# Attention and hop stage of a four-layer graph kernel: the work of one turn put in another order on all engines

**Profiler page.** How to read it: one execution, slowest core, us unless ns; L and a number is a source line. 1 busy time by engine, 2 the same in 40 slices (tenths; PEclk the granted TensorE clock), 3 DMA queues, 4 the chain that set the end, 5 groups by cost and what they waited for, 6 DMA issues and landing times.

```text
span 1838.7 us, 32150 instructions
## 1 busy us (share of the span) xinstructions
PE 1786.4 (97%) x8984; PEld 1497.1 (81%) x8984; DVE 1486.3 (81%) x4338; ACT 934.7 (51%) x2075; POOL 741.0 (40%) x815
## 2 busy tenths in 40 slices
PE   6999999999999999999999999999999999999994
PEld 6998989987678888887888877678888888888883
DVE  5878888787478888888888877588888888888886
ACT  5777878776344444444444444344444444444442
POOL 5989899897122322223322222122222332222221
PEclk9999999999999999999999999999999999999997
DMA  2333323336346766766666676266676666676644
GB/s 98 104 114 118 121 103 125 114 118 197 93 115 160 168 167 159 167 169 158 156 167 165 164 164 162 79 165 172 157 165 178 154 156 169 164 168 160 176 136 136
DMA packets 440865, 270.21 MB, mean 147 GB/s; under 512 B 288368, under 2 KB 362864, under 8 KB 440816
## 3 DMA queue, kind: packets, MB, share of 16 engines
q1 hardware_dynamic: 440816, 269.63, 55.8%
HBM read 168.83 MB, written 100.73 MB: 147 GB/s over the span
## 4 chain that ended last, share of the span: by engine, by line
PE 53%; issue 9%; DVE 6%; DMA 2%; POOL 2%; ACT 1%; SPq 1%; POOLq 0%; ACTq 0%; DVEq 0%
PE l_ring L1518 21%; PE l_ring L1560 12%; PE wide L1597 10%; PE l_ring L1564 10%; DMA half_blocks<-l_turned 1%; POOL l_xT L1086 1%; DVE l_turned L1371 1%; DMA l_halfT<-half_blocks 1%; PE l_ring L1543 1%; POOL l_rstd L1074 1%; DVE l_uT L1237 1%; DVE l_half L1391 0%; DVE l_stats L1312 0%; DVE l_t_l L1445 0%; SPq L987 0%
## 5 line engine op out<-in xcount | busy, mean ns | idle before, releaser
L1081 POOL TENSOR_TENSOR l_kT<-l_kT 128x512 fp32r<-128x512 f32 x64 | 82.9, 1295 | 697.9 <-ACT l_kT L1154 697.9
L1518 PE MATMUL l_ring<-l_wvo,l_xT 128*128 128x512 f32 x1536 | 358.7, 389 | 0.1
L1518 PEld LDWEIGHTS l_ring<-l_wvo,l_xT 128*128 128x128 f32 x1536 | 288.2, 188 | 60.4 <-DVE l_v L1237 0.6
L1118 ACT ACTIVATE l_uT<-l_ring 128x512 fp32r<-128x512 f32 x256 | 151.7, 596 | 275.8 <-PE l_ring L1564 275.8
L1597 PE MATMUL wide<-l_uT,l_xT 128*128 128x512 f32 x1024 | 237.3, 389 | 0.0
L1597 PEld LDWEIGHTS wide<-l_uT,l_xT 128*128 128x128 f32 x1024 | 192.2, 188 | 40.0
L1237 DVE TENSOR_TENSOR l_uT<-l_ring,l_uT 128x512 fp32r<-128x512 f32 x256 | 168.4, 677 | 69.1 <-ACT l_uT L1118 64.6
L1518 PE MATMUL l_ring<-l_v,l_kT 128*128 128x512 f32 x768 | 187.2, 393 | 15.4 <-issue 14.4
L690 PE MATMUL wide<-a_y,a_e 128*128 128x258 f32 x1536 | 193.7, 285 | 0.4 <-POOL a_e L329 0.4
L690 PEld LDWEIGHTS wide<-a_y,a_e 128*128 128x128 f32 x1536 | 189.2, 191 | 0.7 <-POOL a_e L329 0.6
L1518 PEld LDWEIGHTS l_ring<-l_v,l_kT 128*128 128x128 f32 x768 | 145.6, 190 | 46.9 <-issue 14.8
(11 more groups left out here) (144 smaller groups left out, 3278.7 us busy)
## 6 DMA issues: line engine op xcount, KB each, us to landing
l_x_tr<-out_x SPq DMA_DIRECT2D x128, 256.0 KB, 4.6
half_blocks<-l_turned SPq DMA_DIRECT2D x256, 128.0 KB, 3.0
l_halfT<-half_blocks SPq DMA_DIRECT2D x64, 512.0 KB, 4.7
l_s<-out_x SPq DMA_DIRECT2D x32, 1024.0 KB, 5.8
out_x<-l_s SPq DMA_DIRECT2D x64, 512.0 KB, 5.5
a_x_in<-in_x SPq DMA_DIRECT2D x32, 512.0 KB, 3.3
a_x_res<-in_x SPq DMA_DIRECT2D x32, 512.0 KB, 4.1
out_x<-a_yout SPq DMA_DIRECT2D x32, 512.0 KB, 2.8
```

What stands on the lines that cost most here:

```text
L1081: nc.gpsimd.tensor_tensor(lo, kT[:, b].rearrange("p q x t -> p x q t"), hi.bitcast(F32), ALU.subtract).then_inc(kT_ready, 1)
L1118: nc.scalar.activation(target(name, par)[HI], ring[:, order.bank(name)], ACT.Copy).then_inc(hi_ready, 1)
L1518: ins = nc.tensor.matmul(ring[:, bank], lhs(l, k), rhs(r, k), start=(n == 0), stop=(n == 3 * len(ks) - 1))
```

**Starting point.**

| what | before |
|---|---|
| time, median of 3 runs | 1837.62 us (1836.16 to 1844.17) |
| profiled execution, its own time | 1840.5 us |
| span of the profiled execution | 1838.7 us |
| PE busy | 1786.4 us, 97% |
| DVE busy | 1486.3 us, 81% |
| ACT busy | 934.7 us, 51% |
| POOL busy | 741.0 us, 40% |

**Reference program.**

```python
def _L0_gnn_ref(x, wq, wk, wm, bm):
    q = jnp.einsum('c,bcn->bn', wq, x)
    k = jnp.einsum('c,bcn->bn', wk, x)
    scores = q[:, None, :] + k[:, :, None]
    scores = jnp.where(scores > 0, scores, NEG_SLOPE * scores)
    att = jax.nn.softmax(scores, axis=-1)
    agg = jnp.einsum('bcn,bmn->bcm', x, att)
    out = jnp.einsum('oc,bcm->bom', wm, agg) + bm[None, :, None]
    return jax.nn.relu(out)
...
    W = support * kernel
    out = jnp.einsum('bnf,nm->bmf', x, W)
    out = out + bias
    return out
...
x = _layernorm(x + _L0_gnn_ref(x, L0_gnn_wq, L0_gnn_wk, adj, L0_gnn_bm), axis=-1)
x = _layernorm(x + _L1_gnn_ref(x, adj, adj, L1_gnn_bias), axis=-1)
x = _layernorm(x + _L2_gnn_ref(x, adj, ...), axis=-1)
x = _layernorm(x + _L3_gnn_ref(x, adj, ...), axis=-1)
```

**Change tried.** Each engine keeps its operations and does them in another order. Before a turn only the first attention chunk of its batch has been prepared on ACT and POOL (three of the four before), and the first two on DVE (four before); the rest is prepared within the turn. TensorE spreads `q` behind the third attention chunk instead of the second, and runs the first half of the hop straight behind the attention, ahead of `spread_k`. The hop waits for its operands chunk by chunk. On POOL `split_x` waits for the low halves of the hop operand on DVE and stands ahead of the second norm's scalars. ACT's `s0_high` of the second chunk and `second_norm` of the first go elsewhere, and `hop_out` waits for one chunk of the output at a time.

```diff
@@ -354,29 +354,28 @@
                 nc.gpsimd.tensor_tensor(nmr[:], nmean[:], rstd[:, 1], ALU.mult).then_inc(ln_step, 1)
 
             def turn(n, par, before, earlier, earliest, coming, later):
-                e_low(n, par, 3)
-                if before:
+                for c in range(1, NN):
+                    e_low(n, par, c)
+                if before:
+                    first_rstd(n - 1)
                     s0_low(n - 1, 1 - par, 1)
-                    first_rstd(n - 1)
+                if before:
+                    pool.wait_ge(hop_lo, NC * n)
+                if later:
+                    split_x(n + 2)
                 if earlier:
                     second_scalars(n - 2)
-                if later:
-                    split_x(n + 2)
                 if coming:
                     e_low(n + 1, 1 - par, 0)
-                    e_low(n + 1, 1 - par, 1)
                 s0_low(n, par, 0)
-                if coming:
-                    e_low(n + 1, 1 - par, 2)
 
             pool.wait_ge(first_hi, 1)
             nc.gpsimd.tensor_tensor(x2[:, LO, 0], x_in[:, 0], x2[:, HI, 0].bitcast(F32), ALU.subtract).then_inc(x_lo, 1)
             split_x(1)
-            for c in range(3):
-                e_low(0, 0, c)
+            e_low(0, 0, 0)
             turns(pool, turn)
+            first_rstd(BATCH - 1)
             s0_low(BATCH - 1, 1, 1)
-            first_rstd(BATCH - 1)
             second_scalars(BATCH - 2)
             second_scalars(BATCH - 1)
 
@@ -430,23 +429,28 @@
                     nc.scalar.activation(hop2[:, HI, c], hop[:, c], ACT.Copy,
                                          scale=rstd[:, 0, c:c + 1]).then_inc(hop_hi, 1)
 
-            def second_norm(m, par):
+            def second_norm(m, par, *chunks):
                 act.wait_ge(ln_step, 4 * m + 4)
                 act.wait_ge(y_stored, 16 * m)
-                for c in range(NC):
+                for c in chunks:
                     nc.scalar.activation(yout[:, c], s1[par][:, c], ACT.Identity, bias=nmr[:, c:c + 1],
                                          scale=rstd[:, 1, c:c + 1]).then_inc(y_ready, 1)
 
             def turn(n, par, before, earlier, earliest, coming, later):
                 if coming:
                     y_high(n + 1, 1 - par, 0)
-                e_high(n, par, 3)
+                e_high(n, par, 1)
                 if coming:
                     y_high(n + 1, 1 - par, 1)
+                e_high(n, par, 2)
+                if coming:
                     y_high(n + 1, 1 - par, 2)
                     y_high(n + 1, 1 - par, 3)
+                e_high(n, par, 3)
                 if earliest:
-                    second_norm(n - 3, 1 - par)
+                    second_norm(n - 3, 1 - par, 1)
+                if before:
+                    s0_high(n - 1, 1 - par, 1, earlier)
                 if later:
                     x_high(n + 2)
                 if before:
@@ -456,11 +460,9 @@
                 outputs(n)
                 if coming:
                     e_high(n + 1, 1 - par, 0)
-                    e_high(n + 1, 1 - par, 1)
                 s0_high(n, par, 0, before)
-                s0_high(n, par, 1, before)
-                if coming:
-                    e_high(n + 1, 1 - par, 2)
+                if earlier:
+                    second_norm(n - 2, par, 0)
 
             act.wait_ge(x_loaded, 16)
             nc.scalar.activation(x2[:, HI, 0], x_in[:, 0], ACT.Copy).then_inc(first_hi, 1)
@@ -469,13 +471,13 @@
                 y_high(0, 0, c)
             x_high(1)
             exponentials(0)
-            for c in range(3):
-                e_high(0, 0, c)
+            e_high(0, 0, 0)
             turns(act, turn)
-            second_norm(BATCH - 3, 1)
+            s0_high(BATCH - 1, 1, 1)
+            second_norm(BATCH - 3, 1, 1)
             hop_high(BATCH - 1)
-            second_norm(BATCH - 2, 0)
-            second_norm(BATCH - 1, 1)
+            second_norm(BATCH - 2, 0, 0, 1)
+            second_norm(BATCH - 1, 1, 0, 1)
 
         @block.vector
         def _(dve):
@@ -554,8 +556,8 @@
 
             def hop_out(m, par, c, normed=True, banks=HOP_BANK):
                 dve.wait_ge(hop_full, NC * m + c + 1)
-                if normed and c == 0:
-                    dve.wait_ge(y_ready, NC * (m - 1))
+                if normed:
+                    dve.wait_ge(y_ready, NC * (m - 2) + c + 1)
                 nc.vector.tensor_tensor(s1[par][:, c], ring[:, banks[c]], biasb[:], ALU.add).then_inc(s1_ready, 1)
 
             def hop_row_stats(m, par, c):
@@ -585,49 +587,48 @@
                                                    op1=ALU.subtract).then_inc(hop_lo, 1)
 
             def turn(n, par, before, earlier, earliest, coming, later):
+                first = not before
                 if coming:
                     y_low(n + 1, 1 - par, 0)
-                if before:
-                    s0_row_stats(n - 1, 0)
+                e_max(n, 2, first)
                 if coming:
                     y_low(n + 1, 1 - par, 1)
                 if before:
+                    s0_row_stats(n - 1, 0)
+                e_max(n, 3, first)
+                if before:
                     s0_row_stats(n - 1, 1)
+                    first_moments(n - 1)
                 if coming:
                     y_low(n + 1, 1 - par, 2)
                     y_low(n + 1, 1 - par, 3)
                     q_top(n + 1)
-                if before:
-                    first_moments(n - 1)
                 if earlier:
                     hop_row_stats(n - 2, par, 0)
+                    hop_row_stats(n - 2, par, 1)
                 if coming:
                     shifts(n + 1)
-                if earlier:
-                    hop_row_stats(n - 2, par, 1)
-                    second_moments(n - 2)
                 if before:
                     hop_low(n - 1)
                 denominators(n)
+                if earlier:
+                    second_moments(n - 2)
+                if before:
+                    hop_out(n - 1, 1 - par, 0, earliest)
                 if coming:
                     e_max(n + 1, 0)
-                    e_max(n + 1, 1)
-                if before:
-                    hop_out(n - 1, 1 - par, 0, earlier)
                 first_residual(n, 0)
                 first_residual(n, 1)
                 if coming:
-                    e_max(n + 1, 2)
-                if before:
-                    hop_out(n - 1, 1 - par, 1)
-                if coming:
-                    e_max(n + 1, 3)
+                    e_max(n + 1, 1)
+                if before:
+                    hop_out(n - 1, 1 - par, 1, earliest)
 
             for c in range(NN):
                 y_low(0, 0, c)
             q_top(0)
             shifts(0)
-            for c in range(NN):
+            for c in range(2):
                 e_max(0, c, first=True)
             turns(dve, turn)
             for c in range(NC):
@@ -714,13 +715,14 @@
                         pe.wait_ge(y_lo, NN * (m + 2) + 3)
                     else:
                         pe.wait_ge(s1_ready, NC * m)
-                    pe.wait_ge(s0_lo, NC * m + NC)
-                    pe.wait_ge(hop_lo, NC * m + NC)
                 elif banks[1] == banks[0]:
                     pe.wait_ge(s1_ready, NC * m + 1)
                 else:
                     pe.wait_ge(s0_ready, NC * m + NC)
                 for k in range(NC):
+                    if i == 0:
+                        pe.wait_ge(s0_lo, NC * m + k + 1)
+                        pe.wait_ge(hop_lo, NC * m + k + 1)
                     for l, r in PASSES:
                         ins = nc.tensor.matmul(ring[:, banks[i]], hop2[:, l, k, i * P:(i + 1) * P], s02[par][:, r, k],
                                                start=(k == 0 and (l, r) == PASSES[0]),
@@ -732,14 +734,14 @@
                     y_chunks(n + 1, before, earlier)
                 attention(n, par, 0)
                 attention(n, par, 1)
+                attention(n, par, 2)
                 if coming:
                     spread_q(n + 1)
-                attention(n, par, 2)
                 attention(n, par, 3)
+                if before:
+                    hop(n - 1, 1 - par, 0, coming)
                 if coming:
                     spread_k(n + 1)
-                if before:
-                    hop(n - 1, 1 - par, 0, coming)
                 attention_out(n, 0, coming)
                 attention_out(n, 1, coming)
                 if before:
```

**Effect.** New time over old: 0.9959, so close to no change.

| what | before | after |
|---|---|---|
| time, median of 16 runs of each | 1839.43 us | 1832.58 us |
| ratio of after to before, 95% interval | | 0.9959 (0.9949 to 0.9968) |
| span of the profiled execution | 1838.7 us | 1830.5 us |
| one turn of the first stage (mean of 25) | 13.51 us | 13.28 us |
| first TensorE instruction of the second stage | 470.27 us | 463.29 us |

The kernel became about 0.4% faster. A turn is taken from the first and last of the 26 loads of `x` in the loop: they start at 72.0 and 409.7 us before, at 72.1 and 404.2 us after, 25 turns apart. The 0.23 us of a turn make 5.6 us in these 25 turns; the second stage starts 6.98 us earlier, close to the 6.85 us between the medians.

A forecast was written before the change was run, and what follows sets the result against it. The prediction took TensorE, busy 99.07 of 100 us, to set the first stage's time. A gain of about 2 us and added tightness were expected to sum to near zero: 1836 us, range 1822 to 1851.

The forecast's parts named there:

- The chain from the attention through reciprocal and outputs to the transposes stays: First-stage turn: only the two fillers of the wait swap, so TensorE's 0.56 us loss before the transposes stays.
- The gain lies in the wait of the `y` weight loads for the low half, about 2 us: TensorE's `y` weight loads: two `e_max` leave DVE's place ahead of the low half; half of 4.9 us gained, about 2 us.
- The new loops just fit into the turn: DVE and ACT: moved `e_max` put about 1.6 us ahead; spare was 0.85 and 0.93 us; expected to just fit.
- POOL's wait costs about 0.5 us of its free time: POOL in each turn: waiting for the low halves costs about 0.5 us of the 1.2 us it has free.
- The way to the slower side, 0.4 us a turn from late outputs: Reciprocal or outputs late behind moved work: 0.4 us in 30 turns, 12 us, 1850 us; slower by over 0.5%: chance 0.30.

**Why the prediction was right about the outcome, too low about the gain, and wrong about POOL's wait.**

The main cause: before, DVE held TensorE up in each turn, because the low half of the first chunk of `y` (products of the next batch, in four chunks) stood at the end of a long string of DVE work behind the attention, and TensorE's fourth `y` chunk waits for it. The change takes two `e_max` (DVE's writing of attention weights, 0.8 us each) out of that string, so the turn falls from 13.51 to 13.28 us and the kernel from 1839.43 to 1832.58 us. With one `e_max` moved out of the old kernel's string, and nothing else, the turn was 13.31 us and the ratio 0.9980 (0.9970 to 0.9990). With the low half put back behind one `e_max` in the new kernel, the turn was 13.54 us and the ratio 0.9996 (0.9987 to 1.0005). The second stage starts 6.98 us earlier. Of that, 5.5 us are there at the last load of the turns; 1.48 us come behind it, and most of those are not shown to have this cause (see below).

- **The chain from the attention through reciprocal and outputs to the transposes stays: right.** It took 2.21 us before and 2.20 us after. Of the transposes' gap, 0.56 us before, the trace after shows 0.34 us, but that is only another division of the same wait between `spread_k` and the transposes.
- **The gain lies in the wait of the `y` weight loads for the low half, about 2 us: right mechanism, too small.** This is the term that was mis-sized: the prediction took half of the 4.9 us of idle time that the profile put there, without a reason for the half, and the whole wait went. And that wait was not all that the turn lost: 4.9 us over about 28 turns is 0.18 us a turn, where the turn became 0.23 us shorter. The second half of the hop also started sooner in the turn shown, 0.82 us behind the transposes' start (310.40 to 311.22) where it was 0.89 us (314.44 to 315.33): it had waited for `hop_out`, DVE's read of the hop's first half, which now stands ahead of the `e_max`. The kernel gained 6.85 us. That the predicted 1836 us lies only 3.4 us above the measured 1832.58 is in part luck: it was counted from 1837.62 us, a median of three runs, where the median of 16 is 1839.43.
- **The new loops just fit into the turn: right, and closer than it was put.** The reciprocal waited 18.6 us for the attention in the 22 turns from 100 to 400 us before, and 0.3 us in as many turns after. With TensorE's old order in the new kernel, `spread_k` (the transposes of the next turn's `k`) stands ahead of the hop, DVE's string begins half a microsecond later, the third `y` chunk waits for `hop_out`, and the turn is 13.63 us: no gain is left, ratio 0.9996 (0.9985 to 1.0007). So TensorE's order is a needed part and not a gain in itself; put alone into the old kernel it cost 2.1%.
- **POOL's wait costs about 0.5 us of its free time: wrong about what it does.** It costs 0.84 us of POOL's time per turn (18.4 us in 22 turns) and TensorE does not see it. What the prediction left out is what the wait protects. Without it the new kernel took 1891.92 us, ratio 1.0295 (1.0279 to 1.0310): `split_x` (the low half of `x`) on POOL ran beside `hop_low` (the low halves of the hop operand) on DVE, whose mean went from 671 to 1754 ns. The reciprocal stands behind `hop_low`, so the transposes started 4.27 us behind the attention where it was 2.20 us, and the turn grew from 13.28 to 15.33 us.
- **The way to the slower side, 0.4 us a turn from late outputs: did not come.** ScalarE's outputs still wait for the reciprocal, 0.26 us in the turn shown, so ScalarE was not behind.

What stays open are the 1.48 us behind the last load. From there to the second stage it took 60.57 us before and 59.09 us after; with only the one `e_max` moved in the old kernel it took 60.57 us too, and with the low half put back in the new kernel 59.65 us. So 0.92 us of it stay with the low half put back and belong to something else in the change, and the one move had none of it: alone it gained 3.66 us. In the last turn the hop waited 1.87 us for `hop_low` before and 0.62 us after. Behind the longer wait the granted clock was 0.50 (1.2 GHz) from 448.3 to 451.7 us; after, it stayed at 1.00. How much of the 1.48 us is the wait and how much the clock, no run took apart.

**What to carry to other kernels.**

Where the bottleneck engine is 99% busy and waits only a little, follow that little wait back through the engine that released it: list the whole string of operations from its first outside input to the one that is waited for, and ask which of them nobody needs yet. An order on one engine is good only together with the order on the engine that feeds it; here DVE's new order with TensorE's old one gave nothing, and TensorE's new order with DVE's old one cost 2.1%. A wait that looks like pure cost can be what keeps two engines apart, so price a wait by what would run beside what if it were gone.

**What the runs showed of the hardware.**

A DVE operation with two tensors in SBUF was held up where it began while POOL ran one that reads SBUF. `hop_low` (both of its tensors in SBUF) took 467 ns on average with no large POOL operation beside it. Its mean was 671 ns (470 to 931) in the kernel after, where the first of the two in a turn began inside the 1.3 us `s0_low` of POOL, and 1754 ns (914 to 2585) with `s0_low` and then `split_x` beside it; in the stretch shown the second one ended 0.28 us behind `split_x`. POOL's `split_x` itself went only from 2382 to 2553 ns. Operations of DVE with one SBUF tensor or none did not grow, though large POOL operations ran beside them too: with the wait taken out, the residual (PSUM and SBUF) took 746 ns where it was 743, and `e_max` (PSUM) 802 where it was 801.

The Trainium skill, in "SBUF — State Buffer" under "Who interferes with whom", says that a VectorE instruction with two SBUF inputs contends with a GpSimd instruction that reads SBUF, and one with at most one SBUF input, outside the 2-port modes, does not. The traces here agree, with 1754 against 467 ns for the first and 746 against 743 ns for the second.
